# Linear experts on three engines instead of one: VectorE, ScalarE and POOL share the weighted sum, with four output banks and the norm one batch later

## The chip, the cores and the metric

One core of a Trainium2 chip runs the whole program. The metric is device time in microseconds (us), lower is better; the median of three runs of the kernel before is 4407.77 us (4405.17 to 4424.94). Engines: TensorE (PE) multiplies, VectorE (DVE), ScalarE (ACT) and GpSimd (POOL) work on tiles of 128 partitions, SyncE (SP) issues transfers. TensorE writes to PSUM banks, which VectorE and ScalarE read; POOL works on SBUF alone.

## The reference, cut to what matters

Eight layers follow each other on x of shape (8, 512, 128), each as x = x + layer(layernorm(x)): attention, linear experts, attention, linear experts, attention, gated experts, attention, gated experts. The change touches the two layers of linear experts (E = 8, two of them chosen per token, no activation between the two matrices):

```python
logits = xt @ w_gate.T
top_logits, top_idx = jax.lax.top_k(logits, 2)
gates = (one_hot(top_idx, 8) * softmax(top_logits)[..., None]).sum(axis=1)
for e in range(8):
    y = y + gates[:, e:e + 1] * ((xt @ w_in[e].T) @ w_out[e].T)
```

## The kernel before

Tokens x stay in SBUF for the whole program as `core.x` (128 partitions x 32 tiles x 128 channels), and their normalised, transposed copy as `core.xT`. A batch is 512 tokens, four tiles; there are eight batches. Stages follow each other, with a barrier between them.

A stage of linear experts is `stage_ffn` with `hidden` None. TensorE first forms the router's logits (L1158) and the product of the two matrices of each expert (L1166), which ScalarE copies out (L1178). VectorE chooses the two experts and makes `gates` (L1253 to L1265). Since the gates of the six other experts are zero, every expert is computed for every token.

Then the loop over batches. TensorE computes expert e of batch b into one of two banks of `down_bank` (`down`, L1123), four matmuls of 128x128 in fp32, which the profile lists as eight records. VectorE adds it, weighted, to the tokens (`combine`, L1224), four instructions of 128x128; the matmuls of expert e+2 wait for that. After the eighth expert VectorE takes the statistics (`norm_stats`, L112 to L122), POOL computes rstd (L127), VectorE normalises (`norm_apply`, L133, four instructions), TensorE transposes (`norm_turn`, L141) after the second expert of the next batch, and ScalarE copies into `core.xT` (L1184). Semaphores set this order; each engine runs its own instructions in order of program. The first and the last batch are written out, the six between are three turns of a loop with two batches each. ScalarE and POOL do nothing else in the loop. SP loads the next batch's columns into `xcur` (L1098), two batches ahead.

The kernel's other stages are not touched.

Of the kernel before, what the change touches and what calls it, by code (L numbers as in the profile page):

```python
# [17 lines left out]
ALU = mybir.AluOpType  # L18
# [3 lines left out]
P = 128  # L22
B, T, C = 8, 512, 128
TB = T // P
# [1000 lines left out]
def stage_ffn(core, w, experts, hidden):  # L1025
# [3 lines left out]
    E = experts  # L1029
    gated = hidden is not None  # L1030
    CHUNKS = -(-hidden // P) if gated else 0
    H = [min(P, hidden - c * P) for c in range(CHUNKS)] if gated else []
    names = ("weights_loaded", "xcur_even", "xcur_odd", "order_ready", "logits_full", "diff_ready", "exp_ready",
             "up_full", "silu_done", "hidden_done", "down_full", "combined", "var_ready", "rstd_ready", "xn_ready",
             "turned", "taken", "mixed_full", "mixed_taken", "router_loaded")
    (weights_loaded, xcur_even, xcur_odd, order_ready, logits_full, diff_ready, exp_ready, up_full, silu_done,
     hidden_done, down_full, combined, var_ready, rstd_ready, xn_ready, turned, taken, mixed_full,
     mixed_taken, router_loaded) = (core.sem(n) for n in names)
    xcur_ready = [xcur_even, xcur_odd]
    route_chain, chain = Count(core.sem("route_chain")), Count(core.sem("ffn_chain"))  # L1040

    with ExitStack() as ctx:
# [3 lines left out]
        N = B * TB  # L1046
# [7 lines left out]
        loads = []  # L1054
        if gated:
            wg, wu, wd = sb("wg", [P, E, hidden]), sb("wu", [P, E, hidden]), sb("wd", [P, E, CHUNKS, C])
            silu, hid = sb("silu", [P, 2, T]), sb("hidden", [P, 2, CHUNKS, T])
            gate_bank, up_bank = core.psum(ctx, "gate_bank", [P, 2, T]), core.psum(ctx, "up_bank", [P, 2, T])
            loads += [(wg[:, :, :], w["wg"].rearrange("e c i -> c e i")), (wu[:, :, :], w["wu"].rearrange("e c i -> c e i"))]
            loads += [(wd[0:H[c], :, c, :], w["wd"][:, c * P:c * P + H[c], :].rearrange("e i c -> i e c")) for c in range(CHUNKS)]  # L1060
        else:
            F = w["w_in"].shape[1] // P
            w_in, w_out, both = sb("w_in", [P, E, F, C]), sb("w_out", [P, E, F, C]), sb("w_both", [P, E, C])
            mixed_bank = core.psum(ctx, "mixed_bank", [P, 2, T])
            loads += [(w_in[:, :, :, :], w["w_in"].rearrange("e (f p) c -> p e f c", p=P)),
                      (w_out[:, :, :, :], w["w_out"].rearrange("e (f p) c -> p e f c", p=P))]
        down_bank = core.psum(ctx, "down_bank", [P, 2, T])
        logits_bank, norm_bank = core.psum(ctx, "logits_bank", [P, T]), core.psum(ctx, "norm_bank", [P, T])
        logits_view = logits_bank[:, 0:N * E].rearrange("p (n e) -> p n e", e=E)

        def bodies(eng, emit):

            emit(0, 0, True)
            with eng.Fori(0, (B - 2) // 2) as i:
                emit(i * 2 + 1, 1, False)
                emit(i * 2 + 2, 0, False)
            emit(B - 1, 1, False)

        def e_parity(place, e):
            return (place * E + e) % 2  # L1080

        def chunk_parity(place, m):
            return (place * E * CHUNKS + m) % 2

        block = ctx.enter_context(nc.Block())

        @block.sync
        def _(sp):
            sp.dma_start(router[:, :], w["router"]).then_inc(router_loaded, 16)
            for dst, src in loads:  # L1090
                sp.dma_start(dst, src).then_inc(weights_loaded, 16)
            for b in (0, 1):
                sp.dma_start(xcur[:, b, :], core.xT[:, b * T:(b + 1) * T]).then_inc(xcur_ready[b], 16)
            with sp.Fori(0, (B - 2) // 2) as i:
                for u in range(2):

                    sp.wait_ge(down_full, (i * 2 + u + 1) * E)
                    sp.dma_start(xcur[:, u, :], core.xT[:, ds((i * 2 + u + 2) * T, T)]).then_inc(xcur_ready[u], 16)  # L1098

        @block.gpsimd  # L1100
        def _(pool):
            nc.gpsimd.iota(order[:, :], pattern=[[-1, E]], base=E, channel_multiplier=0,
                           allow_small_or_imprecise_dtypes=True).then_inc(order_ready, 1)
            with pool.Fori(0, B) as b:
                pool.wait_ge(var_ready, b + 1)
                norm_rstd(nc, core).then_inc(rstd_ready, 1)

        @block.tensor
        def _(pe):
            def down(b, place, e):  # L1110

                if not (isinstance(b, int) and b == 0 and e < 2):
                    pe.wait_ge(combined, b * E + e - 1)
                if gated:
                    pe.wait_ge(hidden_done, (b * E + e + 1) * CHUNKS)
                for j in range(TB):
                    out = down_bank[:, e_parity(place, e), j * C:(j + 1) * C]
                    if gated:
                        for c in range(CHUNKS):
                            last = nc.tensor.matmul(out, hid[0:H[c], e_parity(place, e), c, j * P:(j + 1) * P],  # L1120
                                                    wd[0:H[c], e, c, :], start=(c == 0), stop=(c == CHUNKS - 1))
                    else:
                        last = nc.tensor.matmul(out, xcur[:, place, j * P:(j + 1) * P], both[:, e, :], start=True, stop=True)  # L1123
                last.then_inc(down_full, 1)

            def up(b, place, e):

                for c in range(CHUNKS):
                    m = e * CHUNKS + c
                    if not (isinstance(b, int) and b == 0 and m < 2):  # L1130
                        pe.wait_ge(hidden_done, b * E * CHUNKS + m - 1)
                    cols = slice(c * P, c * P + H[c])
                    bank = chunk_parity(place, m)
                    nc.tensor.matmul(gate_bank[0:H[c], bank, :], wg[:, e, cols], xcur[:, place, :], start=True, stop=True)
                    nc.tensor.matmul(up_bank[0:H[c], bank, :], wu[:, e, cols], xcur[:, place, :],
                                     start=True, stop=True).then_inc(up_full, 1)

            def turn(b):
                pe.wait_ge(xn_ready, b + 1)
                if not (isinstance(b, int) and b == 0):  # L1140
                    pe.wait_ge(taken, b)
                norm_turn(nc, core, norm_bank).then_inc(turned, 1)

            def body(b, place, is_first):
                pe.wait_ge(xcur_ready[place], (b - place) * 8 + 16)
                if gated:
                    up(b, place, 0)
                for e in range(E):
                    if gated and e + 1 < E:
                        up(b, place, e + 1)  # L1150
                    down(b, place, e)
# [1345 lines left out]
```

## Time and profile before

| | |
|---|---|
| median of three runs | 4407.77 us (4405.17 to 4424.94) |
| the profiled execution | 4411.97 us, span 4410.2 us |
| first stage of linear experts, 590 to 748 us | PE busy 114.1, DVE 102.0, ACT 7.5, POOL 9.2 us |
| its loop over batches | 626.44 to 748.01 us |
| second stage of linear experts, 2385 to 2543 us | PE busy 116.3, DVE 101.0, ACT 7.7, POOL 9.2 us |
| mean granted TensorE clock | 0.912 of 2.4 GHz |

A line of the page names a line of the kernel, an engine, an operation, and out<-in. Times are us unless ns is written; "idle before" is time in which the engine stood in front of the instruction, with what ended it. A busy time of TensorE counts pipelined matmuls and isn't its peak.

### The profile page before, as it was taken

How to read it: one execution, taken by the hardware profiler on the slowest of the kernel's cores; microseconds unless marked ns; L12 is line 12 of the kernel's file. 1: busy time of each engine (PE TensorE's matmuls, PEld its weight loads, DVE VectorE, ACT ScalarE, POOL GpSimd, SP SyncE). 2: the span in 40 equal slices, each digit the busy share in tenths (PEclk: the TensorE clock that was granted, in tenths of full speed). 3: DMA queues.
4: the chain of work that ended last, by engine and by line, in shares of the span. 5: the costliest groups of instructions: out<-in, count | busy, mean ns of one | idle time of the engine just before them, and what ended most of it. 6: DMA issues, size and time to landing. Idle time of an engine off the chain costs nothing. (4 is left out here: it accounts for less than half of the span.)

```text
span 4410.2 us, 71551 instructions
## 1 busy us (share of the span) xinstructions
PE 3563.4 (81%) x22546; PEld 2159.9 (49%) x22546; DVE 3017.5 (68%) x5767; ACT 2380.8 (54%) x4446; POOL 1838.1 (42%) x1734
## 2 busy tenths in 40 slices
PE   3888876799999999999997768989768568888585
PEld 1444455466666666666665623333445322322453
DVE  3666646799998989899996746666342467776423
ACT  1433420699999999999994012323223245555232
POOL 2222101577777666677762032323056410110364
PEclk9988987999999999999997879999879779999698
DMA  2221111111111111111111021212101221210212
GB/s 58 47 49 38 33 49 33 22 26 24 25 24 25 24 25 24 22 27 25 26 22 48 15 72 35 61 34 58 49 26 44 69 54 42 51 39 15 62 43 86
DMA packets 142916, 171.59 MB, mean 39 GB/s; under 512 B 21016, under 2 KB 104156, under 8 KB 142560
## 3 DMA queue, kind: packets, MB, share of 16 engines
q1 hardware_dynamic: 131056, 144.09, 13.7%
q0 software_dynamic: 9216, 18.89, 1.5%
q8 instruction: 198, 3.24, 0.3%
q10 hardware_dynamic: 2304, 4.20, 0.3%
q14 instruction: 142, 1.16, 0.1%
HBM read 86.89 MB, written 36.18 MB: 28 GB/s over the span
## 5 line engine op out<-in xcount | busy, mean ns | idle before, releaser
L796 ACT ACTIVATE probs<-score_bank 128x1024 f32<-128x1024 f32 (+1 forms) x576 | 563.0, 978 | 827.5 <-PE score_bank L673 825.3
L935 DVE TENSOR_REDUCE maxima<-max_bank 128x2 f32<-128x1024 f32 (+2 forms) x576 | 667.6, 1161 | 413.6 <-PE max_bank L633 412.9
L2290 POOL TENSOR_TENSOR g<-knorm,e_tab 128x512 f32<-128x512 f32 (+3 forms) x512 | 450.7, 912 | 372.1 <-ACT knorm L2128 354.5
L688 PE MATMUL out_bank<-probs,v 128*32 128x256 f32 (+2 forms) x4352 | 429.4, 410 | 0.9 <-ACT probs L796 0.6
L673 PE MATMUL score_bank<-q,k 64*128 64x512 bf16 (+4 forms) x1536 | 316.3, 373 | 121.3 <-DVE maxima L935 55.5
L1828 PE MATMUL proj_bank<-xT,pack 128*128 128x512 f32 x768 | 386.6, 613 | 21.4 <-issue 11.4
L633 PE MATMUL max_bank<-k,q 62*128 62x512 bf16 (+5 forms) x1536 | 323.1, 379 | 43.6 <-DMA q<-v_scratch 20.7
L127 POOL TENSOR_TENSOR rstd<-var_eps,minus_half 128x4 f32<-128x4 f32 x64 | 65.0, 1015 | 687.0 <-DVE var_eps L122 686.9
L1874 PE MATMUL y_bank<-v,pT 128*128 128x128 f32 x2560 | 322.6, 284 | 29.1 <-ACT scaled L2159 29.1
L1874 PEld LDWEIGHTS y_bank<-v,pT 128*128 128x128 f32 x2560 | 311.4, 200 | 31.7 <-issue 31.7
L1848 PE MATMUL s_bank<-k,q 128*128 128x512 f32 (+3 forms) x1024 | 299.6, 435 | 4.2 <-POOL q L2272 2.6
L2143 ACT ACTIVATE u<-u,neg_max 128x512 f32<-128x512 f32 (+3 forms) x512 | 281.4, 551 | 1.5
L1593 DVE COPY xgT<-turn_bank 128x128 f32<-128x128 f32 x144 | 41.9, 291 | 339.2 <-PE turn_bank L1431 339.2
L843 POOL TENSOR_TENSOR parts<-turned 128x512 bf16<-128x512 f32 x40 | 50.7, 1268 | 508.0 <-DVE turned L900 508.0
L673 PEld LDWEIGHTS score_bank<-q,k 64*128 64x128 bf16 (+1 forms) x1536 | 91.5, 96 | 323.6 <-issue 151.2
L1984 DVE SCALAR_TENSOR_TENSOR u<-s_bank,qnorm,vnu 128x512 f32<-128x512 f32 (+3 forms) x512 | 244.9, 538 | 0.0
L1848 PEld LDWEIGHTS s_bank<-k,q 128*128 128x128 f32 x1024 | 185.1, 191 | 109.2 <-issue 61.4
L688 PEld LDWEIGHTS out_bank<-probs,v 128*32 128x32 f32 (+1 forms) x4352 | 107.1, 115 | 234.3 <-issue 222.1
L849 POOL TENSOR_TENSOR parts<-flat,parts 128x512 bf16<-128x512 f32 x56 | 65.4, 1168 | 363.1 <-ACT parts L786 358.8
L1997 DVE TENSOR_REDUCE neg_max<-u 128x1 f32<-128x512 f32 (+3 forms) x512 | 211.4, 472 | 0.1
L1991 DVE SCALAR_TENSOR_TENSOR u<-u,coef,l_tab 128x1280 f32<-128x1280 f32 x128 | 207.9, 1624 | 0.0
L1822 PEld LDWEIGHTS proj_bank<-wvo,xT 128*128 128x128 f32 x1024 | 130.5, 199 | 155.1 <-DVE q_parts L1942 107.4
(275 smaller groups left out, 8223.5 us busy)
## 6 DMA issues: line engine op xcount, KB each, us to landing
swapped<-crossed SPq DMA_DIRECT2D x256, 128.0 KB, 2.3
q<-g_scratch SPq DMA_DIRECT2D x96, 128.0 KB, 2.9
xcur<-xT SPq DMA_DIRECT2D x40, 256.0 KB, 2.3
y_all<-expert_rows SPq DMA_DIRECT2D x32, 256.0 KB, 5.3
a_scratch<-parts SPq DMA_DIRECT2D x16, 384.0 KB, 2.5
k<-a_scratch SPq DMA_DIRECT2D x96, 64.0 KB
q<-a_scratch SPq DMA_DIRECT2D x96, 64.0 KB
g_scratch<-parts SPq DMA_DIRECT2D x16, 384.0 KB, 2.5
```

Source lines behind the costliest of these rows:

```text
L633: last = nc.tensor.matmul(bank[:, at:at + cols], q[rows, place, c, h // cfg.lanes, j * P:(j + 1) * P], k[rows, place, c, cfg.khead(h) // c ...
L673: last = nc.tensor.matmul(bank, k[rows, place, c, cfg.khead(h) // cfg.lanes, j * P:(j + 1) * P], q[rows, place, c, h // cfg.lanes, first * ...
L688: last = nc.tensor.matmul(out_bank[ST * r:ST * (r + 1), g % OP, low:high], v[:, place, j, cfg.khead(g * HG + r), :], probs[:, where, r % 2 ...
L796: nc.scalar.activation(probs[:, (g * NS + o) % SLOTS, :, 0:width], score_bank[:, o % SP_, :, 0:width], ACT.Exp, scale=cfg.scale).then_inc( ...
L935: nc.vector.tensor_reduce(out, found, AX_X, ALU.max).then_inc(max_free, 1)
L1828: last = nc.tensor.matmul(out, pack[:, p, PACKED.index(what), :], core.xT[:, b * T:(b + 1) * T], start=True, stop=True)
L1848: last = nc.tensor.matmul(s_place(i), q[:, m % 2, i * P:(i + 1) * P], k[:, m % 4, 0:WIDTH[i]], start=True, stop=True)
L1874: last = nc.tensor.matmul(y_bank[:, i * P:(i + 1) * P], part(pT[:, m % 2], i)[:, j * P:(j + 1) * P], v[:, m % 4, j, :], start=(j == 0), st ...
L1984: nc.vector.scalar_tensor_tensor(part(u[:, m % 4], i), s_place(i), qnorm[:, m % 2, i:i + 1], vnu[:, parity(m), T - WIDTH[i]:T], ALU.add, A ...
L1997: nc.vector.tensor_reduce(neg_max[:, m % 4, i:i + 1], part(u[:, m % 4], i), AX_X, ALU.max, negate=True)\
L2143: nc.scalar.activation(here, here, ACT.Exp, bias=neg_max[:, m % 4, i:i + 1], accum_out=rowsum[:, m % 4, i:i + 1]).then_inc(S["exp_done"], 1)
L2290: last = nc.gpsimd.tensor_tensor(part(g[:, m % 2], i), knorm[:, 0:WIDTH[i]], part(e_tab[:, parity(m)], i), ALU.mult)
```

## The change

`stage_ffn` is replaced by `stage_linear`, and each of the two stages calls it. VectorE adds experts 0, 2, 4 and 6 to the tokens as before. ScalarE multiplies experts 1, 3, 5 and 7 by their gates from PSUM into four places of `weighed`; POOL sums these in three additions of 128x512 into `sums`, and VectorE adds the sum to the tokens in one instruction (`add_sums`). There are four output banks. The statistics of batch b-1 are taken behind expert 2 of batch b, the normalisation behind expert 4, and the transposes behind all eight experts of b. POOL's rstd of batch b-1 stands in front of its additions of batch b. All loops are written out. The body of the new stage:

```diff
-            with pool.Fori(0, B) as b:
-                pool.wait_ge(var_ready, b + 1)
-                norm_rstd(nc, core).then_inc(rstd_ready, 1)
+            for b in range(B):
+                if b > 0:
+                    rstd(b - 1)
+                for i in range(1, len(ODD)):
+                    pool.wait_ge(S["weighed"], b * len(ODD) + i + 1)
+                    if i == 1 and b >= 2:
+                        pool.wait_ge(S["sums_added"], b - 1)
+                    if i > 1:
+                        pool.wait_ge(S["summed"], b * (len(ODD) - 1) + i - 1)
+                    made = nc.gpsimd.tensor_tensor(sums[:, b % 2, :], weighed[:, 0, :] if i == 1 else sums[:, b % 2, :], weighed[:, i, :], ALU.add)
+                    made.then_inc(S["summed"], 1)
+            rstd(B - 1)
...
+            for b in range(B):
+                pe.wait_ge(xcur_ready[b % 2], 16 * (b // 2 + 1))
                 for e in range(E):
+                    down(b, e)
+                if b > 0:
+                    turn(b - 1)
             turn(B - 1)
...
+                for i, e in enumerate(ODD):
+                    act.wait_ge(S["odd_full"], nth(b, e) + 1)
+                    if b > 0:
+                        act.wait_ge(S["summed"], (b - 1) * (len(ODD) - 1) + max(i, 1))
+                    for j in range(TB):
+                        n = b * TB + j
+                        last = nc.scalar.activation(weighed[:, i, j * C:(j + 1) * C], down_bank[:, e % BANKS, j * C:(j + 1) * C], ACT.Copy,
+                                                    scale=gates[:, n, e:e + 1])
+                    last.then_inc(S["weighed"], 1)
...
+            def add_sums(b):
+                dve.wait_ge(S["summed"], (b + 1) * (len(ODD) - 1))
+                dve.wait_ge(S["combined"], nth(b, E - 2) + 1)
+                mine = slice(b * TB, (b + 1) * TB)
+                nc.vector.tensor_tensor(core.x[:, mine, :], sums[:, b % 2, :].rearrange("p (j c) -> p j c", j=TB), core.x[:, mine, :], ALU.add)\
+                  .then_inc(S["sums_added"], 1)
+                dve.wait_ge(S["sums_added"], b + 1)
+                chain.at(b * NORM_STEPS)
+                norm_stats(nc, dve, core, chain, b).then_inc(S["var_ready"], 1)
...
+            for b in range(B):
+                for e in range(0, E, 2):
+                    combine(b, e)
+                    if b > 0 and e == 2:
+                        add_sums(b - 1)
+                    if b > 0 and e == 4:
+                        apply(b - 1)
+            add_sums(B - 1)
+            apply(B - 1)
```

`apply` is the former wait for rstd and `norm_apply`. A matmul waits for the release of its bank by the same engine two of its experts back (`weighed` for odd, `combined` for even experts).

## Rows read from the trace of the kernel before

**Rows 1.** Page, part 1: busy time, share of the span, instructions of each engine.
```profile
PE 3563.4 (81%) x22546; PEld 2159.9 (49%) x22546; DVE 3017.5 (68%) x5767; ACT 2380.8 (54%) x4446; POOL 1838.1 (42%) x1734
```
**Rows 2.** Stretches of the two stages: length, busy per engine, clock, DMA share, GB/s.
```profile
590.00:748.00 158.00, 114.09 (x676) 101.94 (x676) 101.98 (x411) 7.51 (x18) 9.20 (x10) 0.79 0.14 40
2385.00:2543.00 158.00, 116.28 (x680) 104.11 (x679) 101.04 (x408) 7.67 (x19) 9.20 (x10) 0.78 0.14 40
```
**Rows 3.** Waits from 626 to 748 us: total us, times, longest.
```profile
PE norm_bank L141 <- DVE xn L133: 23.3, 8, 5.1
DVE xn L133 <- POOL rstd L127: 9.0, 8, 1.1
```
**Rows 4.** Timeline, one batch, and first and last statistics: start, length, instruction, [idle before].
```profile
636.22 0.29 DVE L114 BATCH_NORM_STATS2 stats<-x 128x6 f32<-128x128 f32 x1
...
649.96 1.12 DVE L1224 SCALAR_TENSOR_TENSOR x<-down_bank,gates,x 128x128 f32 x4 [0.21 <-DVE x L1224]
651.13 0.29 DVE L114 BATCH_NORM_STATS2 stats<-x 128x6 f32 x1
...
652.45 0.17 DVE L122 TENSOR_SCALAR var_eps<-mean_var 128x4 f32<-128x4 f32 x1
652.70 1.01 POOL L127 TENSOR_TENSOR rstd<-var_eps,minus_half 128x4 f32<-128x4 f32 x1 [13.90 <-DVE var_eps L122]
653.74 1.11 DVE L133 TENSOR_SCALAR xn<-x,mean_var,rstd 128x128 f32 x4 [1.12 <-POOL rstd L127]
...
654.90 0.66 PE L141 MATMUL norm_bank<-ident,xn 128*128 128x128 f32 x4 [2.61 <-DVE xn L133]
...
742.49 0.29 DVE L114 BATCH_NORM_STATS2 stats<-x 128x6 f32<-128x128 f32 x1
```
**Rows 5.** Timeline of the loop's start, and of combines behind a turn.
```profile
624.09 2.05 PE L1123 MATMUL down_bank<-w_both,xcur 128*128 128x128 f32 x16 [0.35 <-ACT w_both L1178]
...
626.44 9.73 DVE L1224 SCALAR_TENSOR_TENSOR x<-down_bank,gates,x 128x128 f32<-128x128 f32 x32
...
673.11 1.12 DVE L1224 SCALAR_TENSOR_TENSOR x<-down_bank,gates,x 128x128 f32 x4 [0.93 <-PE down_bank L1123]
674.82 1.13 DVE L1224 SCALAR_TENSOR_TENSOR x<-down_bank,gates,x 128x128 f32 x4 [0.58 <-PE down_bank L1123]
```
**Rows 6.** Stretches, L1123 alone: length, PE and weight loads busy, clock, DMA.
```profile
626.40:742.50 116.10, 81.40 (x496) 72.40 (x496) 0.85 0.04 14
...
671.00:672.00 1.00, 1.00 (x5) 1.00 (x6) 0.50 0.00 0
...
676.00:677.00 1.00, 1.00 (x10) 0.96 (x9) 1.00 0.00 0
```
**Rows 7.** Forms found elsewhere: groups (us, mean ns), one line's min/median/max ns, timeline.
```profile
L2299 POOL TENSOR_TENSOR x<-x,scaled 128x512 f32<-128x512 f32 x128 | 163.7, 1279 | 10.7 <-ACT scaled L2159 10.7
...
L914 DVE TENSOR_TENSOR x<-spare_banks,x x24: 691/692/693, 171.9 to 4078.3; 128x512 f32 x18, 128x512 f32<-128x512 f32 x6
...
1002.07 1.12 ACT L2159 ACTIVATE scaled<-y_bank,recip 128x128 f32<-128x128 f32 x4
```
**Rows 8.** Timeline, normalisation beside POOL additions in two attention stages.
```profile
2361.75 1.27 POOL L2299 TENSOR_TENSOR x<-x,scaled 128x512 f32<-128x512 f32 x1
2361.81 2.06 DVE L133 TENSOR_SCALAR xn<-x,mean_var,rstd 128x128 f32<-128x128 f32 x4 [1.13 <-POOL rstd L127]
...
2703.58 1.16 POOL L850 TENSOR_TENSOR rest<-flat,parts 128x512 f32<-128x512 f32 x1
2704.04 2.53 DVE L133 TENSOR_SCALAR xn<-x,mean_var,rstd 128x128 f32 x4
2704.82 1.16 POOL L852 TENSOR_TENSOR parts<-rest,parts 128x512 bf16<-128x512 f32 x1
```
**Rows 9.** Timeline, the last copy of the first stage.
```profile
747.42 0.59 ACT L1184 COPY xT<-norm_bank 128x512 f32<-128x512 f32 x1 [14.57 <-PE norm_bank L141]
```
**Rows 10.** Waits from 3249 to 3500 us, a stage of routed experts.
```profile
PEld down_bank L1454 <- issue: 1.2, 2, 0.7
```

More of the change, by code:

```diff
@@ L1022, in choose, with stage_linear @@
     chain.settle(dve)
-def stage_ffn(core, w, experts, hidden):
+def stage_linear(core, w, experts):
     nc = core.nc
[L1029 to L1039, printed above, removed]
+    E, N = experts, B * TB
+    BANKS = 4
+    ODD = range(1, E, 2)
+    assert E % BANKS == 0
+    names = ("router_loaded", "weights_loaded", "xcur_even", "xcur_odd", "order_ready", "logits_full", "diff_ready", "exp_ready", "gates_ready",
+             "mixed_full", "mixed_taken", "even_full", "odd_full", "combined", "weighed", "summed", "sums_ready", "sums_added",
+             "var_ready", "rstd_ready", "xn_ready", "turned", "taken")
+    S = {n: core.sem(n) for n in names}
+    xcur_ready = [S["xcur_even"], S["xcur_odd"]]
     route_chain, chain = Count(core.sem("route_chain")), Count(core.sem("ffn_chain"))
@@ L1053, in stage_ffn, with nth @@
         xcur = sb("xcur", [P, 2, T])
[L1054 to L1067, printed above, removed]
+        w_in, w_out, both = sb("w_in", [P, E, F, C]), sb("w_out", [P, E, F, C]), sb("w_both", [P, E, C])
+        weighed, sums = sb("weighed", [P, len(ODD), T]), sb("sums", [P, 2, T])
+        down_bank = core.psum(ctx, "down_bank", [P, BANKS, T])
+        mixed_bank = core.psum(ctx, "mixed_bank", [P, 2, T])
         logits_bank, norm_bank = core.psum(ctx, "logits_bank", [P, T]), core.psum(ctx, "norm_bank", [P, T])
         logits_view = logits_bank[:, 0:N * E].rearrange("p (n e) -> p n e", e=E)
[L1071 to L1083, printed above, removed]
+        loads = [(w_in[:, :, :, :], w["w_in"].rearrange("e (f p) c -> p e f c", p=P)),
+                 (w_out[:, :, :, :], w["w_out"].rearrange("e (f p) c -> p e f c", p=P))]
+        def nth(b, e):
+            return b * (E // 2) + e // 2
         block = ctx.enter_context(nc.Block())
@@ L1108, in _ @@
+            rstd(B - 1)
         @block.tensor
         def _(pe):
[L1110 to L1115, printed above, removed]
-                for j in range(TB):
[L1117 to L1136, printed above, removed]
@@ L1138, in turn @@
-            def turn(b):
[L1139 to L1151, printed above, removed]
-                    if e == 1 and not is_first:
-                        turn(b - 1)
@@ L1155, in _, with down @@
-            pe.wait_ge(router_loaded, 16)
+            def down(b, e):
+                bank = e % BANKS
+                if nth(b, e) >= 2:
+                    pe.wait_ge(S["weighed"] if e % 2 else S["combined"], nth(b, e) - 1)
+                for j in range(TB):
+                    last = nc.tensor.matmul(down_bank[:, bank, j * C:(j + 1) * C], xcur[:, b % 2, j * P:(j + 1) * P], both[:, e, :],
+                                            start=True, stop=True)
+                last.then_inc(S["odd_full"] if e % 2 else S["even_full"], 1)
@@ L1186, in body @@
[L1186 to L1196 removed]
+            for e in range(E):
+                act.wait_ge(S["mixed_full"], e + 1)
+                nc.scalar.copy(both[:, e, :], mixed_bank[:, e % 2, 0:C]).then_inc(S["mixed_taken"], 1)
```

134 lines of the change are left out of this document (53 added, 81 removed).

## The prediction

> **What bounds the kernel now.** I read the busy table first [rows 1]: TensorE is busy 81% of the span and VectorE 68%, an average over nine stages that says nothing about the two stages changed. The table of stretches has them [rows 2]: from 590 to 748 us and from 2385 to 2543 us, 158 us each, 7.2% of the span together. In each VectorE works 102 us of 158, ScalarE 7.5 and POOL 9.2. Within a stage the loop over eight batches runs from 626.44 us to the copy that ends at 748.01. The list of waits over that stretch [rows 3] has TensorE waiting 23.3 us in 8 waits for VectorE's normalised tokens, and VectorE 9.0 us in 8 waits for POOL's rstd.
>
> The timeline of one batch shows the cycle [rows 4]. All eight combines of a batch are on VectorE, 1.12 us of work and 1.34 us of pace each where TensorE and VectorE hand two banks to and fro; then the statistics (651.13 to 652.62), rstd on POOL (to 653.71), the normalisation (to 654.85), the turn on TensorE (654.90 to 655.56). Statistics start at 636.22 in batch 0 and at 742.49 in batch 7: 106.27 us in seven steps, 15.18 us a batch. VectorE is the bound with a TensorE handover inside.
>
> TensorE has two paces [rows 5]. Two experts (16 records) from 624.09 take 2.05 us, 1.02 each, at 2.4 GHz; after a turn the combines start at 673.11 and 674.82, so an expert takes 1.71 us. The granted clock is 0.50 there and 1.00 from 676 on [rows 6]; the mean over the loop is 0.85. So (1 - 0.85)/0.5 x 116.1 = 35 us pass at 1.2 GHz, behind seven gaps: 5.0 us each. What preceded each was a TensorE without matmuls for 2.6 us before the turn.
>
> **The change, part by part.** (1) VectorE loses four of eight combines a batch and gains one add of the four sums. (2) ScalarE weighs the odd experts: four activations of 128x128 from PSUM with a scale column; the same form takes 1.12 us for four elsewhere [rows 7]. So 4.5 us a batch on an engine that has 14 us free; hidden. (3) POOL adds 128x512 three times, 1.28 us each [rows 7], and keeps rstd: 3 x 1.28 + 1.02 = 4.9 us a batch; its own time hides too. (4) Four banks let TensorE run ahead: eight experts at full clock are 8.2 us and never wait for a bank (expert 4 starts at 4.1 us, combine 0 is done at 2.4). (5) The stage is written out: the register instructions of the loop go, which were in the 1.34 us; nothing is left of that term once the combines are off the end of the chain. Loads, router and the first batches' transfers are unchanged; the transfer of a batch's input waits one batch ahead as before.
>
> None of these sets the pace. What does is the new cycle, turn to turn, since TensorE turns batch b-1 behind all experts of b. From the end of a turn:
> - experts 0 to 2 on TensorE: 2 x 1.02 + 1.16 = 3.2 us; combine 2: 0.05 + 1.12. Together 4.4 us at 2.4 GHz.
> - add_sums: 0.05 + 0.69, the price of VectorE's 128x512 add [rows 7]. That row has one operand in PSUM, ours none; I take it as it is, bounds 0.6 to 0.9.
> - statistics 0.05 + 1.49; rstd 0.08 + 1.01 [rows 4]. Combine 4 fits beside rstd. Together 3.4 us.
> - the normalisation. Alone it takes 1.11 us [rows 4]. But now POOL doesn't fall idle behind rstd: its program has the three adds of batch b next, and what they need (experts 1, 3, 5 and 7 weighed) is there. Where POOL adds while VectorE normalises, the trace shows VectorE standing [rows 8]: at 2361.81 the same four instructions take 2.06 us and the first is released only when the POOL add from 2361.75 ends. It is over 0.85 us behind that add's end, what an instruction just released and three more at 0.26 us take. Where two POOL adds follow each other, each stops VectorE again: at 2704.04 four take 2.53 us though the first of the adds had nearly half gone, and end 0.6 us behind the second add, so only one of them had passed; POOL starts that add at 2704.82, 0.08 us behind the one before, and is served ahead of VectorE's second instruction. POOL's gap of 0.08 us is shorter than VectorE's step from one instruction to the next, (1.11 - 0.34)/3 = 0.26 us. So one instruction of VectorE passes between two adds, and three adds stop three of four. From the end of rstd: 3 x 1.27 + 2 x 0.08 = 3.95 us, then the third and fourth instruction 0.34: 4.3 us in place of 1.14.
> - the turn: 0.05 + 0.66 at 2.4 GHz, 1.12 at 1.2 GHz. TensorE was idle from 8.2 us (9.7 if part of it ran at 1.2 GHz) to about 13.5, longer than the gaps behind which the clock fell before. So I take 1.0 us on average.
> - the clock: of 5.0 us at 1.2 GHz per gap, 1.1 lie in the turn and 3.9 behind it; they cost 3.9 x (1 - 1.02/1.71) = 1.5 us on the way to expert 2. Bounds: 0, and three experts at 0.69 = 2.1.
>
> The period: 4.4 + 1.5 + 0.7 + 1.5 + 1.1 + 4.3 + 0.05 + 1.0 = 14.6 us against 15.18. VectorE then works about 8.4 us of it: its relief is real and is spent in a wait.
>
> The Trainium skill, SBUF — State Buffer, section "Who interferes with whom", has the mechanism: VectorE and GpSimd share a port pair as an exclusive lock, taken by VectorE where it runs in a 2-port mode or has two SBUF inputs. Its section "SBUF: two separate sides" says the one that starts first has it "for the whole instruction"; on who comes next it says nothing, which is a rival below.
>
> **The sum.** Batch 0 has no norm: TensorE starts at 624.09 at full clock and is through eight experts at 632.3. Batch 1: combine 2 ends at 632.3 + 4.4 = 636.7; the way to the end of the first turn is 0.7 + 1.5 + 1.1 + 4.3 + 0.05 + 1.1 = 8.8, so 645.5. Six periods: 733.1. Batch 7 then has its last combine done (it runs beside the turn) and its adds too; add_sums 0.7, statistics 1.5, rstd 1.1, a normalisation without POOL beside it 1.1, turn 1.2, copy 0.6: 739.4. The loop before ended at 747.42 + 0.59 = 748.01 [rows 9]. Saved 8.6 us a stage, 17.2 in both. The profiled execution took 4411.97 us (span 4410.2), 4.2 above the median 4407.77. 4411.97 - 17.2 - 4.2 = 4390.6: **4391 us**.
>
> Its own range: with the slow clock costing nothing and the turn fast in most batches the period is 13.6, which gives 14.6 us a stage (4379); with experts 0 to 2 all slow and add_sums at 0.9 it is 15.5, which gives 3.2 a stage (4401), and a few us of scatter beyond.
>
> **The rivals.** A, VectorE waits once and then gets through: the lock is handed to the waiting queue, all four instructions pass behind the first add. For it: behind a single add the three others did follow at once [rows 8]. Against: the pair of adds in the same rows. The page's silence on the order leaves it open. Two blocks rather than three give 1.35 us less in seven turns, 9.4 a stage: 4372. One gives twice that, 4353, and with shorter gaps a little less low clock, 4346.
>
> B, no block at all, the relief counts in full: the normalisation is 1.14 and TensorE idles under 2 us before the turn, so the clock holds in most batches (0.5 us charged instead of 1.5). Period 4.9 + 0.7 + 1.5 + 1.1 + 1.14 + 0.05 + 0.7 = 10.1; end at 641.9 + 60.6 + 5.9 = 708.4, 39.6 a stage: 4329. It needs POOL to reach its adds late, for which nothing in its program speaks.
>
> C, slower: the written-out code. Before, three turns of a loop carried six of eight batches; now each batch is fetched anew by five engines. If the fetch stalls the cycle by more than (4430 - 4391)/16 = 2.4 us a batch, the kernel is slower than before by over 0.5%; at 3 us it is 4439. Against it: the routed experts' stage, itself written out, shows 1.2 us in two waits for issue in front of its largest group of weight loads over 250 us [rows 10].
>
> D, TensorE stays at 1.2 GHz for a whole batch: eight experts 13.7 us plus turn 1.2 = 14.9, hidden in the same cycle of at most 15.5; 4401, inside my range.
>
> **How the numbers follow.** Forecast with D 0.74, A 0.10, B 0.08, C 0.07, anything else 0.01. The range reaches from 4362 (two blocks with some clock won) to 4407; it leaves out B, C and the lower half of A, 19 in 100. About 0.5% (22 us) is what a measurement of this kernel can tell from no change, so faster is below 4386: A, B and about a third of the forecast's mass, 0.42; within 0.50; slower 0.08.
>
> **What would show it.** In the profile after: three POOL adds in a row behind each rstd, and the normalisation from rstd's end taking 4.3 us with instructions of 1.3 us in it (A: one such, B: none); statistics of one batch and the next 14.6 us apart; TensorE idle some 4 us before each turn and at 0.50 clock behind it; no wait of TensorE for a bank; stage end near 739.4 against 748.0. I am wrong if VectorE's four instructions run at 0.34 us each, if the clock stays 1.00 across the turns, or if "issue" leads TensorE's or VectorE's waits.

## The result, and the profile after

The changed kernel takes 4354.66 us (median of 4 runs, 4343.75 to 4365.44) where the kernel before, in runs beside it, takes 4411.13 (4405.17 to 4424.94): a ratio of 0.9859, 95% interval 0.9834 to 0.9883. That is 1.4% faster, and below the range of the forecast (4362 to 4407).

The profiled execution took 4360.96 us, span 4359.2. From the first expert's matmul of batch 0 to the end of the last copy ("the loop" from here on) the two stages took 123.9 and 124.6 us before, 104.5 and 93.1 after: 50.9 us less, of 51.0 us by which the spans differ. Everything outside the loops took 4161.7 us and 4161.6. So by these two profiles the gain lies where the change is, and is three times the 17.2 us forecast. That the rest agrees to 0.1 us is partly chance: in the other profiles below it took 4139 to 4160 us. By the medians each changed kernel below gains 6 to 19 us more than its loops do; with one profile of the kernel before, where that comes from stays open.

Page of the changed kernel, part 1 (answers to [rows 1]):
```profile
PE 3530.6 (81%) x22503; PEld 2149.5 (49%) x22546; DVE 2974.0 (68%) x5527; ACT 2456.4 (56%) x4702; POOL 1901.7 (44%) x1782
```
VectorE is busy for 43.5 us less, ScalarE for 76 more, POOL for 64 more. These shares would not tell a reader that anything was won. The stretches of the two loops do; columns as in [rows 2]:
```profile
630.00:735.00 105.00, 78.30 (x544) 76.17 (x544) 75.02 (x262) 41.64 (x138) 39.07 (x32) 0.80 0.04 16
2397.00:2491.00 94.00, 66.73 (x547) 64.57 (x546) 75.02 (x262) 41.67 (x138) 39.07 (x32) 0.93 0.05 18
```
VectorE's busy time is the same in both to 0.01 us, TensorE's is not, and the clock is 0.80 in one and 0.93 in the other: two loops of the same code, 11 us apart by the clock alone.

Waits from 630 to 732 us (answers to [rows 3]; total us, times, longest):
```profile
PE norm_bank L141 <- DVE xn L133: 21.1, 7, 3.0
DVE xn L133 <- POOL rstd L127: 1.1, 1, 1.1
DVE x L1193 <- PE down_bank L1107: 24.3, 15, 2.3
```
TensorE still waits before each turn, 3.0 us each time (before: 2.61 in the batch of [rows 4]). The wait for rstd is down to the one batch without a combine to put in front of it. VectorE now waits for the experts.

Timeline of one batch, and statistics of the next ones (answers to [rows 4]; start, length, instruction, idle before). From here each row is of the profiled execution of the changed kernel until another is named:
```profile
630.28 14.56 PE L1107 MATMUL down_bank<-w_both,xcur 128*128 128x128 f32 x128 [0.36 <-ACT w_both L1141]
641.46 0.68 DVE L1201 TENSOR_TENSOR x<-sums,x 128x512 f32<-128x512 f32 x1
642.18 0.29 DVE L114 BATCH_NORM_STATS2 stats<-x 128x6 f32<-128x128 f32 x1
643.74 1.02 POOL L127 TENSOR_TENSOR rstd<-var_eps,minus_half 128x4 f32<-128x4 f32 x1 [3.52 <-DVE var_eps L122]
644.73 1.26 POOL L1096 TENSOR_TENSOR sums<-weighed 128x512 f32<-128x512 f32 x1
644.79 3.00 DVE L133 TENSOR_SCALAR xn<-x,mean_var,rstd 128x128 f32<-128x128 f32 x4
646.14 2.78 POOL L1096 TENSOR_TENSOR sums<-sums,weighed 128x512 f32<-128x512 f32 x2
647.85 0.94 PE L141 MATMUL norm_bank<-ident,xn 128*128 128x128 f32 x4 [3.01 <-DVE xn L133]
654.63 0.29 DVE L114 BATCH_NORM_STATS2 stats<-x 128x6 f32<-128x128 f32 x1
```
The order is the one foreseen: rstd, then the three POOL adds, with the normalisation in among them. Its length is not: 3.00 us, where 4.3 were forecast and 1.11 is what it takes alone. The same stretch one instruction at a time:
```profile
646.00 0.33 DVE L133 TENSOR_SCALAR xn<-x,mean_var,rstd 128x128 f32<-128x128 f32 x1
646.14 1.32 POOL L1096 TENSOR_TENSOR sums<-sums,weighed 128x512 f32<-128x512 f32 x1
646.26 1.54 DVE L133 TENSOR_SCALAR xn<-x,mean_var,rstd 128x128 f32<-128x128 f32 x2
647.46 0.33 DVE L133 TENSOR_SCALAR xn<-x,mean_var,rstd 128x128 f32<-128x128 f32 x1
647.60 1.32 POOL L1096 TENSOR_TENSOR sums<-sums,weighed 128x512 f32<-128x512 f32 x1
```
The add from 644.73 ends at 645.99; the next one starts at 646.14, 0.14 us later. VectorE's second instruction starts at 646.00, 0.14 us before that add, and runs free in 0.33 us. The third starts at 646.26, behind it, and stands until the add's end (646.14 + 1.32 = 647.46); the fourth passes in the next gap. Over the whole loop, one line's shortest, median and longest instruction in ns:
```profile
L133 DVE TENSOR_SCALAR xn<-x,mean_var,rstd x32: 332/342/1284, 644.8 to 732.7; 128x128 f32<-128x128 f32 x32
```
In each of seven batches two of the four are stopped (1281, 334, 1283 and 334 ns); in the eighth, which has no add beside it, none, and it takes 1.12 us.

The clock behind the turns, one batch of each stage (stretches before and behind the turn, columns as above):
```profile
684.00:686.40 2.40, 0.00 (x0) 0.00 (x0) 2.40 (x5) 0.61 (x3) 2.11 (x3) 0.84 0.29 109
686.40:691.00 4.60, 4.57 (x22) 4.57 (x23) 2.14 (x8) 0.59 (x2) 1.11 (x1) 0.50 0.02 4
2437.00:2438.50 1.50, 0.00 (x0) 0.00 (x0) 1.50 (x3) 0.00 (x0) 1.36 (x2) 1.00 0.26 96
2438.50:2443.00 4.50, 4.49 (x40) 4.49 (x41) 3.23 (x13) 1.95 (x6) 1.08 (x1) 1.00 0.00 0
```
After the same gap TensorE is at 1.2 GHz in one batch and at 2.4 GHz in another. The distance from one batch's statistics to the next one's, the period, tells what that costs:
```profile
680.76 0.29 DVE L114 BATCH_NORM_STATS2 stats<-x 128x6 f32<-128x128 f32 x1
694.43 0.29 DVE L114 BATCH_NORM_STATS2 stats<-x 128x6 f32<-128x128 f32 x1
...
2422.03 0.29 DVE L114 BATCH_NORM_STATS2 stats<-x 128x6 f32<-128x128 f32 x1
2432.84 0.29 DVE L114 BATCH_NORM_STATS2 stats<-x 128x6 f32<-128x128 f32 x1
```
13.67 us at the slow clock, 10.81 at the fast one, and 12.45 in between. The first stage has periods of 12.45, 12.45, 13.69, 13.67, 13.66 and 13.66; the second 12.45, 10.81, 10.81, 12.44, 10.82 and 10.81. TensorE was at 1.2 GHz for 42.3 us of the first loop and 13.1 of the second. The way in and the way out: the first 16 experts take 14.56 us (0.91 each; inside it 0.89 from one to the next), and the last copy ends at 734.22 + 0.59 = 734.81:
```profile
734.22 0.59 ACT L1147 COPY xT<-norm_bank 128x512 f32<-128x512 f32 x1 [5.05 <-PE norm_bank L141]
```

### The profile page after: what moved, and what is told of

Same layout as the page of the kernel before. It is cut to its first block and busy times, and to the rows that moved or that the text cites. A ratio compares the mean times of both kernels' runs of the same rounds, so it can differ in the third digit from the quotient of the medians.

```text
span 4359.2 us, 70808 instructions
## 1 busy us (share of the span) xinstructions
PE 3530.6 (81%) x22503; PEld 2149.5 (49%) x22546; DVE 2974.0 (68%) x5527; ACT 2456.4 (56%) x4702; POOL 1901.7 (44%) x1782
## 5 line engine op out<-in xcount | busy, mean ns | idle before, releaser
L673 PE MATMUL score_bank<-q,k 64*128 64x512 bf16 (+2 forms) x1504 | 310.0, 374 | 124.6 <-DVE maxima L935 58.0
L633 PE MATMUL max_bank<-k,q 62*128 62x512 bf16 (+3 forms) x1525 | 322.0, 380 | 42.7 <-DMA q<-v_scratch 18.7
```

The costliest lines, as they stand in the source:

```text
L633: last = nc.tensor.matmul(bank[:, at:at + cols], q[rows, place, c, h // cfg.lanes, j * P:(j + 1) * P], k[rows, place, c, cfg.khead(h) // c ...
L673: last = nc.tensor.matmul(bank, k[rows, place, c, cfg.khead(h) // cfg.lanes, j * P:(j + 1) * P], q[rows, place, c, h // cfg.lanes, first * ...
```

## Experiments

The theory after the result: VectorE's normalisation and POOL's adds exclude each other, and the number of stops depends on how wide POOL's gap between two adds is; on top of that comes the clock behind TensorE's wait. Rivals: the block is of another origin, or costs nothing because something else ends as late; the gain comes from the later norm and the four banks, and the sharing of the combines has little part in it. All edits are to the changed kernel; ... in a fence marks lines left out.

| kernel | median us (range) | ratio to before, 95% | loops us | period us | normalisation us | us at 1.2 GHz |
|---|---|---|---|---|---|---|
| e1_same | 4351.83 (4337.27–4355.74) | 0.9861 [0.9843, 0.9879] | 93.1, 98.6 | 10.8, 12.4, 13.6 | 3.00 | 12.5, 28.8 |
| e2_gap | 4370.35 (4369.33–4381.50) | 0.9908 [0.9887, 0.9930] | 109.7, 107.2 | 13.5–14.8 | 4.08 | 37.2, 27.1 |
| e3_gate | 4318.54 (4306.75–4321.22) | 0.9785 [0.9767, 0.9802] | 79.8, 79.8 | 8.93 | 1.11 | 7.5, 6.5 |
| e4_dummy | 4338.67 (4335.85–4341.41) | 0.9827 [0.9808, 0.9845] | 89.9, 89.9 | 10.83 | 3.00 | 2.8, 3.1 |
| e5_alldve | 4356.69 (4353.12–4360.89) | 0.9868 [0.9841, 0.9895] | 99.5, 99.4 | 11.69 | 1.11 | 12.7, 16.0 |
| e6_early | 4399.71 (4389.63–4409.32) | 0.9964 [0.9948, 0.9980] | 122.8, 122.7 | 14.4–15.9 | 1.12 | 45.9, 45.9 |
| e7_late | 4327.38 (4309.21–4327.72) | 0.9787 [0.9754, 0.9820] | 83.1, 83.1 | 9.68 | 3.00 | 5.7, 6.4 |
| e8_late_split | 4301.82 (4298.47–4305.64) | 0.9740 [0.9714, 0.9767] | 72.7, 72.7 | 7.98 | 1.12 | 6.6, 6.3 |
| e9_swap | 4363.69 (4357.19–4371.73) | 0.9887 [0.9871, 0.9904] | 108.2, 107.8 | 13.5–13.7 | 4.22 | 27.8, 27.8 |
| e10_same | 4344.58 (4340.10–4362.32) | 0.9845 [0.9818, 0.9872] | 93.1, 98.6 | 10.8, 12.4, 13.6 | 3.00 | 13.2, 28.7 |

The last four columns are of the profiled execution: loops from the timeline, the period from one batch's statistics to the next one's. e1 to e4 ran beside one another (before: 4415.20), e5 to e8 likewise (4417.77), and e9 with e10 (4415.33). What lies outside the two loops took between 4139 and 4162 us in these profiled executions, with no visible relation to the edit (e1_same and e10_same, the same kernel, 4143.8 and 4155.2), so the loops are the sharper measure.

**e1_same, e10_same: the changed kernel again.**

> The changed kernel again, nothing edited, as the base for the others on the same chip. Both theories expect 4344 to 4366 us. Theory L (VectorE's normalisation is stopped twice a batch by POOL's additions): the four normalising instructions take 3.0 us in every batch with a norm behind it, two of them 1.28 us. Theory K (the period is set apart from that by TensorE's clock): statistics of two batches are 10.8 us apart where the clock behind the turn is 1.00 and 13.7 where it is 0.50; how many of the 12 periods are of either kind may differ from the first profile.

> The changed kernel once more, beside e9 on the same chip: 4340 to 4366 us, periods of 10.8, 12.4 and 13.7 us in another mixture than in e1, the normalisation 3.0 us in each.

4351.83 and 4344.58. The normalisation is 3.00 us in both; the mixture of periods is another one than in the first profile. Of e1_same, the stretches of its two loops:
```profile
618.50:711.70 93.20, 66.41 (x544) 64.44 (x544) 75.06 (x262) 41.28 (x137) 39.09 (x32) 0.93 0.05 18
2373.40:2472.10 98.70, 72.38 (x544) 70.26 (x544) 75.05 (x262) 41.29 (x137) 39.07 (x32) 0.85 0.05 17
```
Here it is the second stage that has the lower clock. Which batches get it changes from run to run: the two loops together took 197.6, 191.7 and 191.7 us in the three profiled executions of this kernel. That is not all of its scatter, since e1_same and e10_same, with equal loops, lie 11.5 us apart (4337.27 and 4348.73).

**e2_gap: POOL's second add waits for nothing but the first.**
```
-                    pool.wait_ge(S["weighed"], b * len(ODD) + i + 1)
+                    if i != 2:
+                        pool.wait_ge(S["weighed"], b * len(ODD) + max(i, 2) + 1)
```


> The wait for the third weighed expert (expert 5) moves ahead of the first addition, so that the second addition has one wait in front of it instead of two. My failed step says that POOL then starts its second addition 0.08 us behind the first instead of 0.14 and stops VectorE's second instruction, not the third. Behind the second addition (two waits, 0.14) two instructions pass. Theory L: the 1.28 us instructions are the first and the second, the sum stays 2.9 to 3.0 us, the time as e1 within 5 us. Rival (VectorE always gets two instructions through between two additions): first and third stay the long ones.

Missed: 4370.35, which is 18.5 above e1_same, where about the same was expected. The timeline of e2_gap:
```profile
653.40 1.26 POOL L1097 TENSOR_TENSOR sums<-weighed 128x512 f32<-128x512 f32 x1
653.47 4.08 DVE L133 TENSOR_SCALAR xn<-x,mean_var,rstd 128x128 f32<-128x128 f32 x4
654.74 2.72 POOL L1097 TENSOR_TENSOR sums<-sums,weighed 128x512 f32<-128x512 f32 x2
```
Add 2 now starts at 654.74, 0.08 us after add 1 (653.40 + 1.26 = 654.66): with one wait the gap is the one of [rows 8]. The instructions take 1281, 1418, 335 and 1281 ns. The second is stopped, as meant. I had overlooked that this leaves the third to pass in the wide gap before add 3, and the fourth to run into add 3, which in the changed kernel it had escaped: three stops where I had counted two. The rule itself holds in every step.

**e9_swap: each add waits for the one before it first, and for the weighed expert second.**
```
-                    pool.wait_ge(S["weighed"], b * len(ODD) + i + 1)
                     if i == 1 and b >= 2:
                         pool.wait_ge(S["sums_added"], b - 1)
                     if i > 1:
                         pool.wait_ge(S["summed"], b * (len(ODD) - 1) + i - 1)
+                    pool.wait_ge(S["weighed"], b * len(ODD) + i + 1)
```


> The changed kernel with the two waits in front of POOL's additions in the other order: first for the addition before, then for the weighed expert. In the changed kernel the wait for the addition before stands by itself behind that addition's end, and the next one starts 0.14 us after it. Theory G (the gap decides how many of VectorE's instructions pass): if the wait for the weighed expert is now the one that stands by itself, it is over while the addition before still runs, both gaps are 0.08 us, and my forecast's picture comes true: first, second and third normalising instruction are stopped, 4.2 to 4.3 us in all, 13.5 to 13.8 us a batch, 4365 to 4380 us. Rival (three stops don't depend on the order of waits, the gap stays 0.14): 3.0 us and the time of e1.

The sharpest test: the same waits on the same semaphores with the same values, in another order. 4363.69 against 4344.58 of e10_same beside it, a little below the 4365 to 4380 expected; the ranges of single executions overlap (4357.19 to 4371.73 and 4340.10 to 4362.32), the loops are far apart. Timeline of e9_swap:
```profile
641.82 1.26 POOL L1096 TENSOR_TENSOR sums<-weighed 128x512 f32<-128x512 f32 x1
641.88 4.22 DVE L133 TENSOR_SCALAR xn<-x,mean_var,rstd 128x128 f32<-128x128 f32 x4
643.08 1.42 DVE L133 TENSOR_SCALAR xn<-x,mean_var,rstd 128x128 f32<-128x128 f32 x1
643.16 1.26 POOL L1096 TENSOR_TENSOR sums<-sums,weighed 128x512 f32<-128x512 f32 x1
644.50 1.26 POOL L1096 TENSOR_TENSOR sums<-sums,weighed 128x512 f32<-128x512 f32 x1
```
Both gaps are 0.08 us (643.08 to 643.16, 644.42 to 644.50), and the instructions take 1282, 1418, 1419 and 334 ns: the three stops and, near enough, the 4.3 us of my forecast. The second instruction (643.08) starts 0.07 us before the add that stops it (643.16); the one that ran free in the changed kernel had started 0.14 us before its add. So an earlier start in the profile is not enough, the lead has to be wide enough. It is so everywhere: of the normalising instructions that start just ahead of an add, in all runs with the stops, the 42 with a lead of 0.07 us (e2_gap, e9_swap) are all stopped, and the 154 with 0.14 us all pass. In the trace of the changed kernel the wait for the add before is a record of its own (from 646.03, behind the end at 645.99), while in e9_swap it is carried by the next add itself. So in the changed kernel it is the order of two lines that decides between two stops and three, 1.2 us in each of fourteen batches and 24 us in the two loops (216.0 against 191.7), the clock's part included.

**e3_gate: POOL's adds wait for the normalisation of the batch before.**
```
+                    if i == 1 and b >= 1:
+                        pool.wait_ge(S["xn_ready"], b)
```


> POOL's three additions of a batch also wait until VectorE has normalised the batch before. Nothing is computed otherwise. Theory L: the normalisation takes 1.11 us instead of 3.00 in all eight batches; the period falls by 1.9 us from 10.8 to 8.9 where the clock holds, and TensorE's idle time before the turn from 3.0 to 1.1 us, so the clock should hold in more batches; 14 x 1.9 = 26 us from the lock and up to 25 us from the clock: 4300 to 4330 us. Rival (the additions come too late for add_sums and the wait moves there): add_sums starts over 1 us after combine 2's end and the time is within 10 us of e1.

4318.54, 33 us below e1_same, from one added wait. Timeline of e3_gate:
```profile
651.58 7.31 PE L1109 MATMUL down_bank<-w_both,xcur 128*128 128x128 f32 x64
658.85 1.11 DVE L133 TENSOR_SCALAR xn<-x,mean_var,rstd 128x128 f32<-128x128 f32 x4
660.02 0.66 PE L141 MATMUL norm_bank<-ident,xn 128*128 128x128 f32 x4 [1.13 <-DVE xn L133]
660.10 1.28 POOL L1098 TENSOR_TENSOR sums<-weighed 128x512 f32<-128x512 f32 x1 [1.28 <-ACT weighed L1160]
```
No stop, TensorE waits 1.13 us, the clock stays at 1.00 until the last batch (to 689.8 us in the first loop), and every period is 8.93 us. This is my rival B, "no block at all", built: I had given it 10.1 us a batch. The eight experts between two turns take 7.31 us, not 8.2.

**e4_dummy: eight more matmuls ahead of each turn,** into a bank that nobody reads any more.
```
                 if b > 0:
+                    for j in range(2 * TB):
+                        nc.tensor.matmul(mixed_bank[:, 0, (j % TB) * C:(j % TB + 1) * C], w_in[:, 0, j % F, :], w_out[:, 0, j % F, :], start=True, stop=True)
                     turn(b - 1)
```


> Behind the eighth expert of each batch with a turn TensorE runs eight more 128x128 fp32 matmuls into a bank that nobody reads (16 records, 1.8 us at full clock), so its idle time before the turn is about 1.2 us instead of 3.0. The output is the same. Theory K: the clock stays at 1.00 through the loop and every period is 10.8 us in both stages; of the 12 periods in the first profile those at 12.4 to 13.7 lose 1.6 to 2.9 us: about 20 to 25 us less than e1. Rival (the long periods come from something else, the clock follows them): periods of 13.7 remain and the time is e1 or, by the added work, up to 10 us more.

4338.67, 13 below e1_same, for work added; 20 to 25 were expected, from the slower mixture of the first profile. Of e4_dummy, the timeline of one turn and the stretch of the loop:
```profile
653.65 1.95 PE L1135 MATMUL mixed_bank<-w_out,w_in 128*128 128x128 f32 x16
656.83 0.66 PE L141 MATMUL norm_bank<-ident,xn 128*128 128x128 f32 x4 [1.23 <-DVE xn L133]
```
```profile
617.00:708.00 91.00, 75.90 (x659) 73.74 (x657) 75.10 (x262) 41.68 (x138) 39.17 (x32) 0.98 0.05 19
```
(The x16 are 8 matmuls of float32, two records each.) The gap is 1.23 us, the normalisation still takes 3.00, and all periods are 10.83 with 3 us at the slow clock in a loop. So 10.8 is the cycle with two stops at full clock, and what the changed kernel has above it, 12.4 to 13.7, is the clock. The clock costs it some 12 us in both loops (191.7 to 179.8), in the first profile 18.

**e5_alldve: VectorE does all eight combines,** in order; ScalarE and POOL do nothing for them. Late norm, four banks and written-out code stay.
```
-                if nth(b, e) >= 2:
-                    pe.wait_ge(S["weighed"] if e % 2 else S["combined"], nth(b, e) - 1)
+                if b * E + e >= BANKS:
+                    pe.wait_ge(S["combined"], b * E + e - BANKS + 1)
...
-                for e in range(0, E, 2):
+                for e in range(E):
                     combine(b, e)
```
and without ScalarE's weighing, POOL's additions and VectorE's add of the sums.

> One part of the change alone: four banks, the norm one batch later and written out, but VectorE adds all eight experts; ScalarE weighs and POOL sums nothing. Theory S (the structure brings most of the gain, the shared work little): VectorE works without a wait, 8 x 1.17 + 1.5 + 1.1 = 12.0 us a batch with a normalisation of 1.11 us; a stage's loop of about 102 us against 124 before and 93 to 105 in the changed kernel; some 4370 us. Rival (taking half the adds off VectorE is what brings the gain): the loop stays over 115 us and the time over 4390 us.

4356.69, some 13 us better than expected, and only 2 to 12 us above the three medians of the changed kernel (4344.58 to 4354.66); its loops take 198.9 us together, those of the changed kernel 191.7 to 197.6. The timeline of e5_alldve:
```profile
650.83 0.29 DVE L114 BATCH_NORM_STATS2 stats<-x 128x6 f32<-128x128 f32 x1
655.52 7.07 DVE L1175 SCALAR_TENSOR_TENSOR x<-down_bank,gates,x 128x128 f32<-128x128 f32 x24
662.51 0.29 DVE L114 BATCH_NORM_STATS2 stats<-x 128x6 f32<-128x128 f32 x1
```
11.69 us a batch, and VectorE is busy in practically all of it: eight combines of 1.17 us, 1.0 for the normalisation and 1.3 for the statistics. So the structure alone takes the period from 15.2 to 11.7.

**e6_early: the sharing without the late norm.** The norm is made at the end of its own batch, as before, and the turn stands behind expert 1 of the next.
```
                 for e in range(E):
                     down(b, e)
-                if b > 0:
-                    turn(b - 1)
+                    if e == 1 and b > 0:
+                        turn(b - 1)
```
with rstd behind the three additions on POOL, and the norm behind each batch's combines on VectorE.

> The other part alone: half the experts go to ScalarE and POOL, four banks, written out, but the norm is taken at the end of its own batch and the turn behind expert 1 of the next, as before the change. Theory S: expert 7, its weighing, the last addition, add_sums, statistics, rstd, normalisation and turn follow each other with nothing beside them, about 14 to 15.5 us a batch, partly at 0.50 clock; a stage's loop of 112 to 124 us, 4390 to 4415 us. Rival: under 12 us a batch.

4399.71: 0.4% below before, as was expected. Waits of e6_early from 630 to 690 us:
```profile
DVE x L1199 <- POOL sums L1094: 9.1, 4, 2.3
PE norm_bank L141 <- DVE xn L133: 21.2, 4, 5.3
```
VectorE has lost half of its combines, but waits 2.3 us a batch for POOL's sums, and TensorE waits 5.3 us before each turn, 46 us at 1.2 GHz in each loop. Its two loops together are only 3 us shorter than those of the kernel before; the rest of the 18 us between the medians lies outside them, in the part that scatters.

**e7_late: the turn moved behind expert 1 of the batch after the next.**
```
                 for e in range(E):
                     down(b, e)
-                if b > 0:
-                    turn(b - 1)
+                    if e == 1 and b >= 2:
+                        turn(b - 2)
+            turn(B - 2)
             turn(B - 1)
...
-                if b > 0:
-                    take(b - 1)
+                    if i == 0 and b >= 2:
+                        take(b - 2)
+            take(B - 2)
             take(B - 1)
```
ScalarE's copies out of the bank move with the turns.

> The changed kernel with the turn of a batch moved behind expert 1 of the batch after the next, so that TensorE has experts to run while VectorE normalises; POOL's additions stop VectorE as before. Theory L: VectorE becomes the bound with no wait but the lock: 4 x 1.17 + 0.73 + 1.5 + 3.0 = 10.0 us a batch, clock 1.00; loop about 85 us a stage against 90 in e4; 4325 to 4335 us. Rival (the lock only filled time in which VectorE would have waited for TensorE): the period is 8.9 or less.

4327.38; 9.68 us a batch, a little better than expected. Its loop, of e7_late:
```profile
618.00:701.50 83.50, 66.29 (x546) 61.80 (x544) 74.54 (x262) 41.65 (x138) 39.16 (x32) 0.97 0.06 20
```
The two stops are still there (3.00 us), but no matmul waits for them: VectorE, busy 74.5 of 83.5 us, sets the pace with its stops in it.

**e8_late_split: e7_late, and rstd between POOL's first add and its second,** the latter two behind the normalisation.
```
-                if b > 0:
-                    rstd(b - 1)
                 for i in range(1, len(ODD)):
+                    if i == 2 and b > 0:
+                        rstd(b - 1)
+                        pool.wait_ge(S["xn_ready"], b)
```

> As e7, and POOL's program is reordered: its first addition ahead of rstd, the other two behind VectorE's normalisation. Theory L: the normalisation takes 1.11 us and the period is VectorE's work alone, 4 x 1.17 + 0.73 + 1.5 + 1.15 = 8.1 us, up to 0.7 more if add_sums (two inputs in SBUF) meets the first addition; loop 75 to 78 us a stage against 79.8 in e3; 4300 to 4312 us. Rival (TensorE or the sums now end last): 8.9 us as in e3 and the time within 5 us of it.

4301.82, 2.6% below before, the fastest of all. Of e8_late_split, its loop, and a piece of its timeline:
```profile
624.00:697.40 73.40, 63.58 (x547) 61.59 (x546) 62.33 (x262) 41.02 (x138) 38.70 (x32) 0.96 0.06 23
```
```profile
655.31 1.12 DVE L133 TENSOR_SCALAR xn<-x,mean_var,rstd 128x128 f32<-128x128 f32 x4
656.34 2.15 DVE L1196 SCALAR_TENSOR_TENSOR x<-down_bank,gates,x 128x128 f32<-128x128 f32 x8
656.50 2.71 POOL L1097 TENSOR_TENSOR sums<-sums,weighed 128x512 f32<-128x512 f32 x2 [1.23 <-DVE xn L133]
```
POOL's two adds now run beside the combines (8 instructions in 2.15 us). Each of these takes 341 ns at the median, as in the kernel before, and none over 351: with one operand in PSUM they are not stopped. Whether it is the operand or the operation that spares them was not tried apart. VectorE's busy time falls from 75 to 62 us a loop, which is 13 us that it had spent standing inside an instruction. The period is 7.98 us; TensorE's eight experts and turn (7.31 + 0.66 us) fill it, and VectorE's work is 62.3/8 = 7.8.

## Why the prediction was wrong

**The bound, the cycle and the places were right.** The loop is set by the cycle turn, experts 0 to 2, combine 2, add of the sums, statistics, rstd, normalisation, turn. The add took 0.68 us for 0.69. Three POOL adds stand behind each rstd and stop the normalisation: e3_gate holds them back and it takes 1.11 us, with every instruction left in. TensorE waits 3.0 us before each turn and the clock falls behind some of them. No wait of TensorE for a bank shows; VectorE's wait for rstd is gone in all batches but one. ScalarE and POOL's own work is hidden.

**The step that failed: "POOL's gap of 0.08 us is shorter than VectorE's step … three adds stop three of four … 4.3 us in place of 1.14".** The gap of 0.08 us was right for the pair that I had read it from [rows 8], where it stood behind a single wait. In the changed kernel each add has two waits, and the one for the add before is written last; POOL's gap is then 0.14 us, VectorE's next instruction passes, and two of four are stopped: 3.00 us. Swapping the two waits (e9_swap) gives 0.08 us, three stops and 4.22 us; e2_gap shows both gaps in one batch. That is worth 11.2 us a stage: e9_swap's loops average 108.0 us, the six of the changed kernel that were profiled 96.8. Of it 7 x 1.22 = 8.5 are the stop itself; the other 2.7, by subtraction, I put down to the clock. The count of two was priced under rival A, to which I gave 0.10, but A's mechanism, that all four pass behind the first add, did not occur either: what happened lies between A and my forecast. Two blocks with all else as forecast were 13.3 us a batch (14.6 - 1.3) and 4372 us. That the first stage of the profiled execution averages 13.3 is luck of its clock; the second averages 11.4. And 4372 lies inside my range: the miscounted stop alone would not have left it, the two terms below took the time out.

**The size that was off: "an expert takes 1.02".** I had it from two experts in 2.05 us [rows 5], a stretch that holds the start and the end of a run of matmuls as well. In a long run an expert is 0.89 us: eight between two turns take 7.31 us in e3_gate. (0.89 is from the start of one expert to the next; 7.31 also holds the end of the last matmul.) Three of them are 0.4 us a period, and eight at the start 0.9.

**The term with the right sign and no fixed size: the clock.** I charged every period 1.5 us behind the turn and 0.34 in it. Without them, with two stops and 0.89, the sum is 14.6 - 1.3 - 0.4 - 1.8 = 11.1; measured 10.8 (e4_dummy, all periods). The other 0.3 us are joints: in e4_dummy expert 0 starts 0.17 us before the turn's last matmul ends, and the add of the sums 0.09 us before the end of combine 2, where I had 0 and 0.05 behind it. At the slow clock it was 13.67, so the full charge is 2.8 us, more than my 1.8; but of the 24 periods in the profiled executions of the changed kernel and of e1_same ten went without it and eight had 1.6 us of it. My picture of it as a constant fee behind every gap was wrong, and the trace of the kernel before could have shown it. Two of its stretches at 0.50, after the turns of two batches:
```profile
641.90:645.20 3.30, 3.30 (x16) 3.01 (x15) 2.15 (x9) 0.00 (x0) 0.00 (x0) 0.50 0.00 0
669.20:676.00 6.80, 6.14 (x28) 5.83 (x29) 5.01 (x19) 0.58 (x1) 0.00 (x0) 0.50 0.00 0
```
The 5.0 us that I took for each gap were the mean of shorter and longer ones. Pace, joints and clock together are the 7.3 us by which even e9_swap, which has the three stops of my forecast, beats its loop of 115.3 us (739.4 - 624.1). A slip of 0.02 us in the stop (3 x 1.27 + 2 x 0.08 is 3.97, not 3.95) changes nothing.

Divided by these loops, the saving a stage is 8.6 us forecast, 7.3 of pace, joints and clock (115.3 to e9_swap's 108.0) and 11.2 of the third stop with its clock (to 96.8): 27.1, or 27.4 against the mean of both loops before (124.2). This splits the miss; it is no independent check, since each term is a difference of loops.

**The rivals.** B was false for this kernel and, built as e3_gate, showed that I had priced it too slow: 8.93 us a batch for my 10.1. C is false: no "issue" stands among the larger waits of the two loops, and e5_alldve, written out too, has VectorE busy in practically all of 11.69 us a batch. D, a whole batch at 1.2 GHz, did not occur: in the batch from 680.76 the clock is back within 8 us of the turn. Of my signs of being wrong one came in part: the clock stayed at 1.00 across some turns. The 0.50 for "within 0.5%" was too much: it hung on one gap read from one pair of instructions.

**Where the gain comes from.** e5_alldve shows it: later norm, four banks and written-out code without any sharing give nearly the same time (4356.69 against 4344.58 to 4354.66). e6_early, with the sharing, the banks and the written-out code but without the late norm, gives 0.4%, and 3 us in the two loops. So without the later norm the rest brings next to nothing. What the sharing takes from VectorE goes back into stops and slow clock, as forecast; the structure is what pays. What the late norm is worth without the banks or the written-out code was not tried. The sharing adds to it as soon as nothing of its cost stands in the cycle: with the stops taken away (e3_gate 8.93 us a batch, e8_late_split 7.98), with the stops left but no matmul waiting for them (e7_late, 9.68), or, least, with the clock held up (e4_dummy, 10.83), where VectorE alone needs 11.69.

The Trainium skill, SBUF — State Buffer, section "Who interferes with whom", calls the shared port pair an exclusive lock: who issues first has it for the whole instruction, and the other "fully blocks". The traces agree that a stopped instruction waits for the whole add: 334 ns free, and 1281 to 1419 ns where a POOL add holds it. By the starts that the profile shows, the first one does not always win: in e9_swap VectorE's instruction of 643.08 is stopped by an add that starts at 643.16. Who is next when the lock comes free was worth 24 us here.

## What to carry to other kernels

When work moves to POOL, ask what VectorE runs at that moment: here the normalisation, from SBUF to SBUF, stopped for a whole POOL add each time, while the combines, which read PSUM, passed. One wait that holds POOL back until the short VectorE step is over was worth 33 us here. Measure a pace in a run long enough to divide by, and an operation's gap under the very waits that it will have.

## What was not expected of the hardware

- The order of two waits ahead of a POOL instruction changes its gap behind the instruction before: 0.14 us where the wait for that instruction is written last, behind one already satisfied, and 0.08 us where it is written first or is alone. VectorE's next instruction starts within 0.01 us of the add's end in both cases; it passes in the wide gap and is stopped in the narrow one (medians 4344.58 against 4363.69 us).
- A stopped instruction counts as busy in the profile: of 75 us busy on VectorE in a loop, 62 were left when the stops were gone (e8_late_split). The sign is one line with instructions of two lengths (334 and 1281 ns).
- Behind the same wait of 3.0 us TensorE's clock was at 0.50 in some batches and 1.00 in others, 13.67 or 10.81 us a period; behind waits of 1.1 to 1.2 us (e3_gate, e4_dummy) no period was lengthened. What tells the batches apart stays open.
